# Factorization machine on one core: the next-to-last chunk loaded in two parts, the last rows in another order

### Which function is being tuned?

```python
B, VOCAB, F = (1024, 50000, 64)        # x: int32, 0 or 1
xf = x.astype(V.dtype)                 # V: float32 (VOCAB, F), bias: (VOCAB, 1)
xv = xf @ V
sum_sq = jnp.sum(xv * xv, axis=-1)
sq_sum = xf @ jnp.sum(V * V, axis=-1)
second_order = 0.5 * (sum_sq - sq_sum)
linear = g_bias + xf @ bias
return linear + second_order[:, None]
```

### What was edited?

The last two chunks, rather than the last alone, are loaded in two parts of eight and four tiles, each second part with a semaphore of its own. The tail is no longer led by two full tiles: six full tiles and the short last one come for the first half of the batch (two pieces), then for the second half (four tiles, two tiles, the short one). ScalarE's looks at the last rows go from five to three; the last covers two pieces. VectorE looks at three tiles and the short one of the first half, where it looked at two and the short one. Its flag of the row maximum is formed before the sums of the first half, and the flag of ScalarE's looks between the square and the last reduction of the second half.

```diff
+PARTED = 2
 PART_SUBS = 4
-LEAD = 2
-MID = TAIL - LEAD - 1
-MID_ROW = TAIL_ROW + LEAD * P
-END_ROW = MID_ROW + MID * P
-HALF_AT = [LEAD * BATCH, LEAD * BATCH + (MID + 1) * BANK]
-PIECES = [(0, LEAD, P, 0, BATCH, 0),
-          (LEAD, MID, P, 0, BANK, HALF_AT[0]),
-          (LEAD + MID, 1, LAST_ROWS, 0, BANK, HALF_AT[0] + MID * BANK),
-          (LEAD, MID // 2, P, BANK, BANK, HALF_AT[1]),
-          (LEAD + MID // 2, MID // 2, P, BANK, BANK, HALF_AT[1] + MID // 2 * BANK),
-          (LEAD + MID, 1, LAST_ROWS, BANK, BANK, HALF_AT[1] + MID * BANK)]
-HALF_PIECE = [2, 5]
+FULL = TAIL - 1
+END_ROW = TAIL_ROW + FULL * P
+HALF_AT = [h * TAIL * BANK for h in range(HALVES)]
+LATE = 2
+PIECES = [(0, FULL, P, 0, BANK, HALF_AT[0]),
+          (FULL, 1, LAST_ROWS, 0, BANK, HALF_AT[0] + FULL * BANK),
+          (0, FULL - LATE, P, BANK, BANK, HALF_AT[1]),
+          (FULL - LATE, LATE, P, BANK, BANK, HALF_AT[1] + (FULL - LATE) * BANK),
+          (FULL, 1, LAST_ROWS, BANK, BANK, HALF_AT[1] + FULL * BANK)]
+HALF_PIECE = [1, 4]
-SQUARED = [(0, 0, LEAD * BATCH), (1, MID * BANK // 2, MID * BANK // 2), (3, 0, MID // 2 * BANK),
-           (4, 0, MID // 2 * BANK), (5, 0, BANK)]
-CHECKED = [(1, 0, MID * BANK // 2), (2, 0, BANK)]
+SQUARED = [([0], FULL // 2 * BANK, FULL // 2 * BANK), ([2], HALF_AT[1], (FULL - LATE) * BANK),
+           ([3, 4], HALF_AT[1] + (FULL - LATE) * BANK, (LATE + 1) * BANK)]
+CHECKED = [(0, 0, FULL // 2 * BANK), (1, 0, BANK)]
...
-                if c < CHUNKS - 1:
+                if c < CHUNKS - PARTED:
                     pool.dma_start(x_bf[s][:, :], x_main[c, :, :]).then_inc(x_landed[s], 16)
                 else:
                     pool.dma_start(x_bf[s][:, 0:PART_WORDS], x_main[c, :, 0:PART_WORDS]).then_inc(x_landed[s], 16)
-                    pool.dma_start(x_bf[s][:, PART_WORDS:], x_main[c, :, PART_WORDS:]).then_inc(last_part_landed, 16)
+                    pool.dma_start(x_bf[s][:, PART_WORDS:], x_main[c, :, PART_WORDS:]).then_inc(second_part_landed[c - CHUNKS + PARTED], 16)
...
-            nc.scalar.activation(act_warm[:, :], ones[:, :], ACT.Square).then_inc(second_part_in, CHUNKS - 1)
-            act.wait_ge(last_part_landed, 16)
-            act.wait_ge(second_part_in, CHUNKS - 1)
-            nc.scalar.activation(act_warm[:, :], ones[:, :], ACT.Square).then_inc(second_part_in, 1)
+            nc.scalar.activation(act_warm[:, :], ones[:, :], ACT.Square).then_inc(second_part_in, CHUNKS - PARTED)
+            for i in range(PARTED):
+                act.wait_ge(second_part_landed[i], 16)
+                act.wait_ge(second_part_in, CHUNKS - PARTED + i)
+                nc.scalar.activation(act_warm[:, :], ones[:, :], ACT.Square).then_inc(second_part_in, 1)
...
-            sum_parts(0)
-            sum_parts(1)
             dve.wait_ge(top_step, steps + 1)
             nc.vector.tensor_scalar(row_wide[:, 0:1], top_of_row[:, :], float(BF16_256), None,
                                     ALU.is_ge).then_inc(top_flagged, 1)
+            sum_parts(0)
+            sum_parts(1)
+            square(0)
             finish_y(0)
             sum_parts(2)
             sum_parts(3)
+            square(1)
             dve.wait_ge(piece_squared, len(SQUARED))
             nc.vector.tensor_scalar(row_wide[:, 1:], square_sums[:, :], SQUARE_256, None, ALU.is_ge).then_inc(sums_flagged, 1)
             finish_y(1)
```

More of the change, by code:

```diff
@@ L44 @@
 V_WORDS = GROUP * VB
+PARTED = 2
 PART_SUBS = 4
 PART_WORDS = PART_SUBS * CHUNK * BATCH
-LEAD = 2
-MID = TAIL - LEAD - 1
-MID_ROW = TAIL_ROW + LEAD * P
-END_ROW = MID_ROW + MID * P
-HALF_AT = [LEAD * BATCH, LEAD * BATCH + (MID + 1) * BANK]
-PIECES = [(0, LEAD, P, 0, BATCH, 0),
-          (LEAD, MID, P, 0, BANK, HALF_AT[0]),
-          (LEAD + MID, 1, LAST_ROWS, 0, BANK, HALF_AT[0] + MID * BANK),
-          (LEAD, MID // 2, P, BANK, BANK, HALF_AT[1]),
-          (LEAD + MID // 2, MID // 2, P, BANK, BANK, HALF_AT[1] + MID // 2 * BANK),
-          (LEAD + MID, 1, LAST_ROWS, BANK, BANK, HALF_AT[1] + MID * BANK)]
-HALF_PIECE = [2, 5]
+FULL = TAIL - 1
[8 more added lines that the diff above has]
+HALF_PIECE = [1, 4]
 G_ROW = 96
-SQUARED = [(0, 0, LEAD * BATCH), (1, MID * BANK // 2, MID * BANK // 2), (3, 0, MID // 2 * BANK),
-           (4, 0, MID // 2 * BANK), (5, 0, BANK)]
-CHECKED = [(1, 0, MID * BANK // 2), (2, 0, BANK)]
-assert HALVES == 2 and MID == 4
+SQUARED = [([0], FULL // 2 * BANK, FULL // 2 * BANK), ([2], HALF_AT[1], (FULL - LATE) * BANK),
+           ([3, 4], HALF_AT[1] + (FULL - LATE) * BANK, (LATE + 1) * BANK)]
+CHECKED = [(0, 0, FULL // 2 * BANK), (1, 0, BANK)]
+assert HALVES == 2 and FULL == 6
 NPARTS = 3
@@ L84, with fm_kernel @@
 SQUARE_256 = 256.0 * 256.0
-def fm_kernel(nc, x_main, x_lead, x_mid, x_end, v_start, v_groups, v_all, g_bias, out):
+def fm_kernel(nc, x_main, x_full, x_end, v_start, v_groups, v_all, g_bias, out):
     with ExitStack() as ctx:
@@ L133, in fm_kernel @@
         x_landed = [sem(f"x_landed{s}") for s in range(SLOTS)]
-        last_part_landed = sem("last_part_landed")
+        second_part_landed = [sem(f"second_part_landed{i}") for i in range(PARTED)]
         second_part_in = sem("second_part_in")
@@ L182, in end_cols @@
         def end_cols(h):
-            return slice(HALF_AT[h] + MID * BANK, HALF_AT[h] + (MID + 1) * BANK)
+            return slice(HALF_AT[h] + FULL * BANK, HALF_AT[h] + TAIL * BANK)
         def bank_parts(k):
@@ L223, in _ @@
                 sp.wait_ge(wide_chunk_summed, CHUNKS)
-                sp.dma_start(x_wide[:, 0:LEAD * BATCH], x_lead[:, :]).then_inc(wide_x_landed, 16)
                 for h in range(HALVES):
                     at = HALF_AT[h]
-                    end = at + MID * BANK
-                    sp.dma_start(x_wide[:, at:end], x_mid[h, :, :]).then_inc(wide_x_landed, 16)
+                    end = at + FULL * BANK
+                    sp.dma_start(x_wide[:, at:end], x_full[h, :, :]).then_inc(wide_x_landed, 16)
                     sp.dma_start(x_wide[0:LAST_ROWS, end:end + BANK], x_end[h, :, :]).then_inc(wide_x_landed, 16)
@@ L247, in _ @@
                     pool.dma_start(x_bf[s][:, 0:PART_WORDS], x_main[c, :, 0:PART_WORDS]).then_inc(x_landed[s], 16)
-                    pool.dma_start(x_bf[s][:, PART_WORDS:], x_main[c, :, PART_WORDS:]).then_inc(last_part_landed, 16)
+                    pool.dma_start(x_bf[s][:, PART_WORDS:], x_main[c, :, PART_WORDS:]).then_inc(second_part_landed[c - CHUNKS + PARTED], 16)
             pool.wait_ge(constants_set, CONSTANTS)
             for i, (t, n, rows, lo, cols, at) in enumerate(PIECES):
[L251 to L254, removed]
+                if t < FULL:
+                    src = x_full[lo // BANK, :, t * BANK:(t + n) * BANK]
                 else:
@@ L260, in _, with sum_squares @@
         def _(act):
-            def sum_squares(i, of, first, n):
-                rows = PIECES[of][2]
-                act.wait_ge(piece_landed[of], 16)
+            def sum_squares(i, pieces, first, n):
+                for of in pieces:
+                    act.wait_ge(piece_landed[of], 16)
                 if i:
                     act.wait_ge(piece_squared, i)
-                nc.scalar.activation(squares_off[0:rows, 0:n], piece_bf(of)[:, first:first + n], ACT.Square,
-                                     accum_out=square_sums[0:rows, i:i + 1]).then_inc(piece_squared, 1)
+                nc.scalar.activation(squares_off[:, 0:n], x_tail[:, first:first + n], ACT.Square,
+                                     accum_out=square_sums[:, i:i + 1]).then_inc(piece_squared, 1)
             act.wait_ge(constants_set, CONSTANTS)
-            nc.scalar.activation(act_warm[:, :], ones[:, :], ACT.Square).then_inc(second_part_in, CHUNKS - 1)
-            act.wait_ge(last_part_landed, 16)
-            act.wait_ge(second_part_in, CHUNKS - 1)
-            nc.scalar.activation(act_warm[:, :], ones[:, :], ACT.Square).then_inc(second_part_in, 1)
-            for i, (of, first, n) in enumerate(SQUARED):
-                sum_squares(i, of, first, n)
+            nc.scalar.activation(act_warm[:, :], ones[:, :], ACT.Square).then_inc(second_part_in, CHUNKS - PARTED)
[3 more added lines that the diff above has]
+                nc.scalar.activation(act_warm[:, :], ones[:, :], ACT.Square).then_inc(second_part_in, 1)
+            for i, (pieces, first, n) in enumerate(SQUARED):
+                sum_squares(i, pieces, first, n)
             act.wait_ge(flag_ready, 1)
@@ L282, in _ @@
                     nc.scalar.copy(x_wide[:, 0:X_WORDS].bitcast(F32), x_wide[:, 0:X_WORDS]).then_inc(wide_x_converted, 1)
-                act.wait_ge(wide_x_landed, (CHUNKS + 1 + 2 * HALVES) * 16)
+                act.wait_ge(wide_x_landed, (CHUNKS + 2 * HALVES) * 16)
                 at = TAIL * BATCH
@@ L320, in check @@
                     dve.wait_ge(x_landed[s % SLOTS], (body * (BODY // SLOTS) + s // SLOTS + 1) * 16)
-                if last and s == BODY - 1 and k == PART_SUBS:
-                    dve.wait_ge(last_part_landed, 16)
```

(19 more changed lines are left out.)

### What did one profiled run look like?

How to read it: one execution, slowest core, us unless ns; L and a number is a source line. 1 busy time by engine, 2 the same in 40 slices (tenths; PEclk the granted TensorE clock), 3 DMA queues, 4 the chain that set the end, 5 groups by cost and what they waited for, 6 DMA issues and landing times.

```text
span 513.4 us, 7549 instructions
## 1 busy us (share of the span) xinstructions
PE 333.4 (65%) x3133; PEld 314.6 (61%) x3133; DVE 420.9 (82%) x587; ACT 7.9 (2%) x13; POOL 22.7 (4%) x43
## 2 busy tenths in 40 slices
PE   1258756467664677756578673778757587566697
PEld 0257746467664667655567573667646577566596
DVE  8998878789787888878798787897878798788887
ACT  1000000000000000000000000000000000000004
POOL 1000000000000000000000000000000000030000
PEclk9997878888787888787887797887878878788889
DMA  9999999999999999999999999999999999999995
GB/s 245 231 250 214 223 237 227 232 216 235 225 234 230 215 242 228 229 237 212 252 220 225 236 221 240 214 236 226 234 226 221 239 218 244 218 221 218 214 206 102
DMA packets 7975, 115.49 MB, mean 225 GB/s; under 512 B 1025, under 2 KB 1185, under 8 KB 3745
## 3 DMA queue, kind: packets, MB, share of 16 engines
q0 software_dynamic: 5520, 102.40, 93.1%
q1 hardware_dynamic: 2448, 13.02, 6.5%
HBM read 217.81 MB, written 0.00 MB: 424 GB/s over the span
## 4 chain that ended last, share of the span: by engine, by line
PE 56%; another core or an unknown queue 25%; DMA 17%; issue 1%; DVE 1%; POOL 0%; POOLq 0%
PE acc L448 56%; DMA x_all<-x_main 17%; DVE xv L377 0%; DVE y_sb L385 0%; DVE xv L383 0%; POOL x_all L245 0%; DVE row_wide L407 0%; DVE row_wide L401 0%; DVE wide_count L410 0%; POOLq L553 0%
## 5 line engine op out<-in xcount | busy, mean ns | idle before, releaser
L448 PE MATMUL acc<-w_bf,x_all 128*128 128x198 bf16 x3072 | 326.6, 278 | 166.2 <-DMA x_all<-x_main 166.2
L448 PEld LDWEIGHTS acc<-w_bf,x_all 128*128 128x128 bf16 x3072 | 309.3, 110 | 184.2 <-issue 130.5
L324 DVE TENSOR_TENSOR top_bits<-top_bits,x_all 128x2048 uint16<-128x2048 uint16 x192 | 235.1, 1225 | 83.0 <-DMA x_all<-x_main 77.3
L245 POOL DMA_DIRECT2D x_all<-x_main x31 | 18.3, 593 | 418.0 <-PE acc L448 417.2
L300 DVE TENSOR_REDUCE v_sum<-v_sq 128x12 f32<-128x768 f32 (+1 forms) x33 | 30.9, 935 | 0.0
L307 DVE TENSOR_TENSOR w_bf<-v_rest,w_bf 128x768 bf16<-128x768 f32 x32 | 30.7, 959 | 0.0
L298 DVE TENSOR_TENSOR v_rest<-v_in,w_bf 128x768 f32<-128x768 f32 x30 | 28.5, 951 | 0.0
L296 DVE TENSOR_TENSOR v_sq<-v_in 128x768 f32<-128x768 f32 x30 | 28.5, 950 | 0.0
L302 DVE CAST w_bf<-v_rest 128x768 bf16<-128x768 f32 x32 | 17.7, 553 | 0.0
L295 DVE CAST w_bf<-v_in 128x768 bf16<-128x768 f32 x30 | 16.6, 553 | 0.0
L453 PE MATMUL acc<-zeros 128*128 128x512 bf16 x4 | 1.9, 627 | 10.1 <-DVE x_tail L356 10.1
(11 more groups left out here) (44 smaller groups left out, 27.3 us busy)
## 6 DMA issues: line engine op xcount, KB each, us to landing
x_all<-x_main POOLq DMA_DIRECT2D x31, 3072.0 KB, 51.3
v_in<-v_groups SPq DMA_DIRECT2D x15, 780.0 KB, 20.2
x_all<-x_main POOLq DMA_DIRECT2D x1, 2048.0 KB, 42.4
x_all<-x_main POOLq DMA_DIRECT2D x1, 1024.0 KB, 46.4
v_first<-v_start SPq DMA_DIRECT2D x1, 1007.5 KB, 4.8
x_tail<-x_lead POOLq DMA_DIRECT2D x1, 512.0 KB, 48.4
x_tail<-x_mid POOLq DMA_DIRECT2D x1, 512.0 KB, 50.3
x_tail<-x_mid POOLq DMA_DIRECT2D x2, 256.0 KB, 51.3
```

The source lines that it names most:

```text
L245: pool.dma_start(x_bf[s][:, :], x_main[c, :, :]).then_inc(x_landed[s], 16)
L324: nc.vector.tensor_tensor(top_bits[:, :], top_bits[:, :], x_sub(s % SLOTS, k).bitcast(U16), ALU.max).then_inc(x_checked, 1)
L448: mm = nc.tensor.matmul(block_of(q), x[:, n * P:(n + 1) * P], w, start=False, stop=False, skip_group_check=True)
```

### How fast was the old version?

| | |
|---|---|
| time, median of three runs | 514.95 us (514.5 to 515.3) |
| the profiled execution | 515.15 us, span 513.4 us |
| PE busy | 333.4 us (65%) |
| DVE busy | 420.9 us (82%) |
| ACT busy | 7.9 us (2%) |
| DMA, mean | 225 GB/s; 115.49 MB as written |
| HBM read | 217.81 MB, 424 GB/s over the span |

### What was predicted before the run?

Transfers of x bound the bulk of the run, TensorE the last 30 us; +0.75 us from the later third bank's reduction, less 0.1 for looks and flags, gave 515.6 us, range 514.3 to 516.3.

### What happened to the run time?

Change in run time: +0.17%.

| | before | after |
|---|---|---|
| median of 16 runs | 514.63 us (514.37 to 515.3) | 515.5 us (515.07 to 516.7) |
| profiled execution | 515.15 us, span 513.4 us | 516.03 us, span 514.2 us |
| ratio of the medians | | 1.0017 (95% interval 1.001 to 1.0024) |

A forecast was written before the change was run, and what follows sets the result against it.

The forecast's parts named there:

- the slow start: TensorE before the last chunk: idles 6 us, so the slow start is moved there from the next-to-last chunk, not removed.
- The chunk's start and end: Next-to-last chunk: first eight tiles land near 480.7, work runs warm and is over near 489.2, where before near 496.3.
- The last chunk: TensorE's last chunk: starts 1.05 us earlier, takes 9.7 to 10.7 us, say 10.2, against 8.35 warm; ends near 505.5.
- The sum: End of the kernel: third bank's reduction near 510.3 instead of 509.55, +0.75 us less 0.1, so 515.6.
- VectorE would no longer hold this reduction back by about 0.15 us: Third bank's reduction: starts two matmuls earlier; before, VectorE's previous reduction held it about 0.15 us.
- The further 0.1 us: Last rows: merging ScalarE's looks and moving flags is worth within 0.1 us, subtracted in the sum.
- that TensorE sets the end before the change: Last 30 us before the change: TensorE runs without a gap from 485.60 until 509.53 and sets the end.
- The other branch: Clock stays high after the idle: last chunk would end near 503.6 and the run near 514.0.

### Why was the prediction right, and where its argument was not?

**The main cause.** The split lets TensorE finish the next-to-last chunk 6 us before the last one lands. TensorE then idles, its granted clock falls to about half (0.53 from 495 to 500 us), and the slow start that before hit the next-to-last chunk hits the last one, where next to no slack is left behind it: 10.49 us instead of about 8.35. With the split alone the kernel took 516.0 us against 514.82 for the kernel before beside it; with everything but the split it took 514.62. With the clock held up through that idle time by matmuls of zeros, the changed kernel fell from 515.5 to 514.7 us, the time of before, and its last chunk took 8.36 us. So the split is the cause, and it acts through the clock.

**The chunk's start and end.** It was forecast that the first eight tiles would be there near 480.7 and the chunk done near 489.2. They were worked on from 480.67 for 8.35 us, to 489.02. With the split alone the work began without a gap behind the chunk before, as the forecast had it, and ended at 489.20; in the profile of the whole change that earlier chunk happened to run at the full clock, and TensorE waited 1.33 us for the landing.

**The last chunk.** It was forecast at 10.2 us, from a range of 9.7 to 10.7, and measured 10.49 in the profile, 10.25 with the split alone. The range was too narrow at the top: in the profile of before, the same 96 matmuls took 9.98 to 10.98 us after idle times of 6.2 to 6.8 us. The Trainium skill, "TensorE: Matmul & The Clock Gate", section "Part 1: The HAM clock gate", calls the number of matmuls at the low clock run-variable. This case shows such a spread even within one execution: in the profile of after, from 301 us on, the slow chunks of the same 96 matmuls took from 9.69 to 11.17 us after idle times of 4.2 to 6.7 us.

**The sum.** The forecast put the third bank's reduction (VectorE's first sum of the second half; what follows it to the store is short) at 510.3 instead of 509.55, 0.75 us later, less 0.1 us for flags and looks. It came at 510.37, 0.82 us later. That VectorE would no longer hold this reduction back by about 0.15 us was part of the 0.75, and held. The further 0.1 us was not there: from that reduction to the store it is 1.97 us before (511.52 - 509.55) and 1.98 after (512.35 - 510.37).

**The step that failed: that TensorE sets the end before the change.** That was read from one execution, of 515.15 us, while the median was 514.63. In that profile the last two chunks took 19.14 us and TensorE never waited for the last rows. But with both of those chunks held at the full clock, the kernel before took 514.65 us, and TensorE waited for a piece of the last rows at 507.98. So two limits lie close together: the landing of the last rows, with a time near 514.6 us, and the work that TensorE still has to do then, which ends later only when the slow start of the next-to-last chunk is long. With everything but the split the two chunks took 18.15 us, and TensorE waited 0.23 us for the landing.

The 31 executions of before beside the experiments fall into two groups: 16 took 514.4 to 514.82 us, at a mean granted clock of 0.847 to 0.850, and 15 took 515.07 to 515.48, at 0.845 to 0.847. With the next-to-last chunk held at the full clock the second group is gone (11 executions, none above 514.88). In the second group, then, TensorE set the end, and the profile that the forecast was read from is of that kind. For the first group it is an estimate: in the six profiles of this case the time is 3.6 to 3.7 us more than the store's start, and the store starts 1.97 to 1.98 us behind the third bank's reduction, which puts the third bank's reduction of a 514.63 us execution near 509.0, where it began in the three profiles with a wait for the last rows (509.03, 509.04 and 509.14). No profile of such an execution of before was taken.

**What was luck.** The forecast added 0.65 us to 514.95, the median of three runs. Over 16 runs the median before is 514.63, 0.32 us lower, and the change between the medians is 0.87 us, 0.22 us larger; the two errors nearly cancel, and 515.6 met 515.5. That 0.87 between the medians and 0.82 between the profiles are alike is chance too: the first goes from the landing limit to a typical execution after, the second from a long execution before to a long one after (516.03 us).

**The other branch.** The prediction said that if the clock stayed high the run would end near 514.0, which takes the 1 us that the last chunk would end earlier (503.6 instead of 504.58) straight off the time. With the clock held high the last chunk did end at 503.75, but half of the last rows, 28 matmuls, could start only at 506.71, because their transfer had not landed; the time was 514.7 us.

### What carries over to other kernels?

When work is made to start earlier on an engine that then only waits for the next transfer, ask what the wait does to that engine: here the last chunk could start about 1 us earlier and, after 6 us of idle time, took 2.1 us longer. In this kernel the same slow start cost little one chunk earlier, where the landing of the last rows mostly covered it, and the most directly before the end. Before a difference is taken from one profile, set its own time beside the median: a profile 0.5 us above the median may show the other of two close limits. The times of many executions, sorted, show whether there are two groups.

### What did the runs show that was not expected?

Matmuls of zeros can keep the granted clock up. In the changed kernel 22 of them (4.91 us) filled most of the idle time before the last chunk: the granted clock was 1.00 from 490 to 500 us, where it had been 0.78 and then 0.53. The length of a slow start is not fixed by the idle time before it: in the profile of after, the same 96 matmuls took 9.93 us after 5.05 us of idle time and 11.12 us after only 4.71.

```profile
441.75 9.93 PE L448 MATMUL acc<-w_bf,x_all 128*128 128x198 bf16 x96 [5.05 <-DMA x_all<-x_main]
456.40 11.12 PE L448 MATMUL acc<-w_bf,x_all 128*128 128x198 bf16 x96 [4.71 <-DMA x_all<-x_main]
```
